# Node pass: h split at column 96, with the tails of two tiles in one transpose

## The diff under test

Each tile of h is split at column 96. The first 96 columns (`HEAD`) are transposed as before, and a row of ones below them in `hta` carries the bias. The other 64 columns of two neighbouring tiles lie side by side in a new buffer, `h_tail`, which a third relu instruction of ScalarE fills from the normalised values; one transpose then serves two tiles, and leaves the tail of one in partitions 0 to 63 and that of the other in partitions 64 to 127 of `htb`. The weights of the tail are loaded into both halves. The products of two tails follow one another in the program, each with 64 rows, into different banks of PSUM: tiles 0 and 2 now lie in one bank, 1 and 3 in the other.

```diff
+HEAD = S0 + V0
...
@@ -175,7 +176,8 @@
         rstd = sb("rstd", [P, 2, G], F32)
         eps = sb("eps", [P, 1], F32)
         hta = sb("hta", [P, 2, W], F32)
-        htb = sb("htb", [P, 2, W], F32)
+        htb = sb("htb", [P, 2, W // 2], F32)
+        h_tail = sb("h_tail", [P, 2, G, S0], F32)
 
 
         et = sb("et", [KE, 2, W], BF16)
@@ -517,9 +520,12 @@
         def _(act):
 
             act.wait_ge(s_zero, 1)
-            for to, rows in rows_in_order(wta, wtb, wu[0:D, :]):
-                act.dma_start(to, rows).then_inc(s_wuload, 16)
-            act.dma_start(wtb[V0:V0 + 1, :], bu.rearrange("(o n) -> o n", o=1)).then_inc(s_wuload, 16)
+            vec = wu[S0:D, :].rearrange("(c i) n -> c i n", i=3)
+            act.dma_start(wta[0:S0, :], wu[0:S0, :]).then_inc(s_wuload, 16)
+            act.dma_start(wta[S0:HEAD, :], vec[:, 0, :]).then_inc(s_wuload, 16)
+            act.dma_start(wta[HEAD:HEAD + 1, :], bu.rearrange("(o n) -> o n", o=1)).then_inc(s_wuload, 16)
+            for n in range(4):
+                act.dma_start(wtb[V0 * n:V0 * (n + 1), :], vec[:, 1 + n % 2, :]).then_inc(s_wuload, 16)
 
             def deviation(b):
                 act.wait_ge(s_var, b.g + 1)
@@ -536,13 +542,18 @@
                 nc.scalar.activation(h_s[:, b.slot, :, S0:D].rearrange("p g (i c) -> p g i c", i=3),
                                      z_s[:, b.par, :, S0:D].rearrange("p g (c i) -> p g i c", i=3),
                                      ACT.Relu).then_inc(s_h, 1)
+                if after(b.g, 2):
+                    act.wait_ge(s_ht_ps, b.g - 1)
+                nc.scalar.activation(h_tail[:, b.par, :, :].rearrange("p g (i c) -> p g i c", i=2),
+                                     z_s[:, b.par, :, S0:D].rearrange("p g (c i) -> p g i c", i=3)[:, :, 1:3, :],
+                                     ACT.Relu).then_inc(s_tail, 1)
 
             def copy_transposed(b):
                 act.wait_ge(s_ht_ps, b.g + 1)
                 if after(b.g, 2):
                     act.wait_ge(s_base_ps, b.g - 1)
-                nc.scalar.activation(hta[:, b.par, :], ps[:, b.par, :], ACT.Copy)
-                nc.scalar.activation(htb[0:V0, b.par, :], ps[0:V0, 2, :], ACT.Copy).then_inc(s_ht, 1)
+                nc.scalar.activation(hta[0:HEAD, b.par, :], ps[0:HEAD, b.par, :], ACT.Copy)
+                nc.scalar.activation(htb[:, b.par, :], ps[:, 2, 0:W // 2], ACT.Copy).then_inc(s_ht, 1)
                 act.wait_ge(s_et_ps, b.g + 1)
                 if after(b.g, RING):
                     act.wait_ge(s_est[b.slot2], b.turn * 16)
@@ -675,24 +686,23 @@
         def _(dve):
             v = nc.vector
 
-            v.memset(wtb[:, :], 0.0).then_inc(s_zero, 1)
+            v.memset(wta[:, :], 0.0).then_inc(s_zero, 1)
             for m in (wub[:, :, :], wmtb[:, :, :], bmc[:, :]):
                 last = v.memset(m, 0.0)
             last.then_inc(s_zero, 1)
             v.memset(bias_b[:, :, :], 0.0)
             v.memset(ones_b[:, :], 0.0)
-            for m, value in ((htb[:, :, :], 0.0), (perm_a[:, :], 0.0), (perm_b[:, :], 0.0), (eps[:, :], EPS)):
+            for m, value in ((hta[HEAD:HEAD + 1, :, :], 1.0), (perm_a[:, :], 0.0), (perm_b[:, :], 0.0), (eps[:, :], EPS)):
                 last = v.memset(m, value)
             last.then_inc(s_prep, 1)
             dve.wait_ge(s_const, 6)
             dve.wait_ge(s_prep, 1)
-            v.memset(htb[V0:V0 + 1, :, :], 1.0)
             for row in (0, V0, S0):
                 v.memset(ones_b[row:row + 1, :], 1.0)
 
             dve.wait_ge(s_const, 9)
             v.tensor_copy(perm_a[0:S0, 0:S0], ident[0:S0, 0:S0])
-            for m, r0, i3 in ((perm_a, S0, 0), (perm_a, S0 + V0, 1), (perm_b, 0, 2)):
+            for m, r0, i3 in ((perm_a, S0, 0), (perm_b, 0, 1), (perm_b, V0, 2), (perm_b, S0, 1), (perm_b, HEAD, 2)):
                 last = v.tensor_copy(m[r0:r0 + V0, S0:D].rearrange("r (c i) -> r i c", i=3)[:, i3, :],
                                      ident[r0:r0 + V0, r0:r0 + V0])
             last.then_inc(s_prep, 1)
@@ -740,7 +750,7 @@
             def normalise(b):
                 dve.wait_ge(s_rstd, b.g + 1)
                 if after(b.g, 2):
-                    dve.wait_ge(s_h, b.g - 1)
+                    dve.wait_ge(s_tail, b.g - 1)
                 for t in range(G):
                     last = v.tensor_scalar(z_s[:, b.par, t, :], x_s[:, b.slot, t, :], mv[:, b.par, t, 0:1],
                                            rstd[:, b.par, t:t + 1], ALU.subtract, ALU.mult)
@@ -749,9 +759,9 @@
             def add_base(b):
                 dve.wait_ge(s_base_ps, b.g + 1)
                 for j in range(2):
-                    last = v.tensor_tensor(x_s[:, b.slot, 2 * j:2 * j + 2, :],
+                    last = v.tensor_tensor(x_s[:, b.slot, j::2, :],
                                            ps[:, 3 + 2 * b.par + j, 0:2 * D].rearrange("p (a b) -> p a b", a=2),
-                                           x_s[:, b.slot, 2 * j:2 * j + 2, :], ALU.add)
+                                           x_s[:, b.slot, j::2, :], ALU.add)
                 last.then_inc(s_base, 1)
 
             pass_over_nodes(dve, (statistics, 0), (invert, 1), (aggregate, 0), (normalise, 1), (add_base, 4))
@@ -870,9 +880,11 @@
                 if after(b.g, 1):
                     pe.wait_ge(s_ht, b.g)
                 for t in range(G):
-                    nc.tensor.transpose(ps[:, b.par, P * t:P * (t + 1)], h_s[:, b.slot, t, 0:P], ident[:, :])
-                for t in range(G):
-                    last = nc.tensor.transpose(ps[0:V0, 2, P * t:P * (t + 1)], h_s[:, b.slot, t, P:D], ident[:, :])
+                    nc.tensor.transpose(ps[0:HEAD, b.par, P * t:P * (t + 1)], h_s[:, b.slot, t, 0:HEAD], ident[:, :])
+                pe.wait_ge(s_tail, b.g + 1)
+                for n in range(2):
+                    last = nc.tensor.transpose(ps[:, 2, P * n:P * (n + 1)],
+                                               h_tail[:, b.par, 2 * n:2 * n + 2, :].rearrange("p a k -> p (a k)"), ident[:, :])
                 last.then_inc(s_ht_ps, 1)
                 pe.wait_ge(s_ep, b.g + 1)
                 if after(b.g, 1):
@@ -886,10 +898,23 @@
                 pe.wait_ge(s_ht, b.g + 1)
                 if after(b.g, 2):
                     pe.wait_ge(s_base, b.g - 1)
-                for t in range(G):
-                    o = ps[:, 3 + 2 * b.par + t // 2, D * (t % 2):D * (t % 2 + 1)]
-                    mm(o, hta[:, b.par, P * t:P * (t + 1)], wta[:, :], start=True, stop=False)
-                    last = mm(o, htb[:, b.par, P * t:P * (t + 1)], wtb[:, :], start=False, stop=True)
+                def head(t, start):
+                    o = ps[:, 3 + 2 * b.par + t % 2, D * (t // 2):D * (t // 2 + 1)]
+                    return mm(o, hta[0:HEAD + 1, b.par, P * t:P * (t + 1)], wta[0:HEAD + 1, :], start=start, stop=not start)
+
+                def tail(t, start):
+                    o = ps[:, 3 + 2 * b.par + t % 2, D * (t // 2):D * (t // 2 + 1)]
+                    rows, n = slice(S0 * (t % 2), S0 * (t % 2 + 1)), t // 2
+                    return mm(o, htb[rows, b.par, P * n:P * (n + 1)], wtb[rows, :], start=start, stop=not start)
+
+                for t in (0, 1):
+                    head(t, True)
+                for t in (0, 1):
+                    tail(t, False)
+                for t in (2, 3):
+                    tail(t, True)
+                for t in (2, 3):
+                    last = head(t, False)
                 last.then_inc(s_base_ps, 1)
 
             pass_over_nodes(pe, (product, 2), (transposes, 0))
```

More of the change, by code:

```diff
@@ L147, in tp_message_passing @@
         perm_a = sb("perm_a", [P, D], F32)
-        perm_b = sb("perm_b", [V0, D], F32)
+        perm_b = sb("perm_b", [P, D], F32)
         src_i = sb("src_i", [P, NB, G], I32)
@@ L231, in tp_message_passing @@
         s_h = sem("node_relu")
+        s_tail = sem("node_relu_tail")
         s_ht_ps = sem("node_transposed")
@@ L708, in _ @@
             last.then_inc(s_tables, 1)
-            dve.wait_ge(s_wuload, 80)
+            dve.wait_ge(s_wuload, 112)
             v.tensor_tensor(wta[:, :], wta[:, :], perm_a[:, :], ALU.add)
-            v.tensor_tensor(wtb[0:V0, :], wtb[0:V0, :], perm_b[:, :], ALU.add).then_inc(s_wt, 1)
+            v.tensor_tensor(wtb[:, :], wtb[:, :], perm_b[:, :], ALU.add).then_inc(s_wt, 1)
             dve.wait_ge(s_const, 12)
```

## What the kernel has to compute

```python
h = relu(layernorm(x))                        # 50,000 x 160
tp = tensor_product(h[dst], edge_attr, W1, W2, W3, W4)
agg = segment_sum(tp @ Wm + bm, src, num_segments=50000)
out = x + h + concat([h, agg], axis=-1) @ Wu + bu
```

## Where the time went without the edit

| | |
|---|---|
| time of the profiled execution | 1879.62 us |
| its span | 1877.9 us |
| node pass (read from the busy times of the engines) | about 20 to 385 us of the span |
| busy in 200 to 250 us: TensorE, VectorE, ScalarE, GpSimd | 48.38, 45.46, 36.91, 26.09 of 50 us |
| granted TensorE clock there; at 400 to 420 us, between the passes | 1.00; 0.50 |
| DMA engines busy and bytes moved, 90 to 100 us | 1.02, 395 GB/s |
| the same, 110 to 120 us | 1.02, 383 GB/s |
| the same, 200 to 250 us | 0.97, 312 GB/s |
| the same, 250 to 300 us | 0.94, 313 GB/s |

### Its profile

How to read it: one execution, slowest core, us unless ns; L and a number is a source line. 1 busy time by engine, 2 the same in 40 slices (tenths; PEclk the granted TensorE clock), 3 DMA queues, 4 the chain that set the end, 5 groups by cost and what they waited for, 6 DMA issues and landing times.

```text
span 1877.9 us, 44630 instructions
## 1 busy us (share of the span) xinstructions
PE 1765.4 (94%) x13148; PEld 1059.7 (56%) x13148; DVE 1770.5 (94%) x3374; ACT 1276.0 (68%) x2554; POOL 1343.0 (72%) x1392
## 2 busy tenths in 40 slices
PE   5999999959999999999999999999999999999995
PEld 5888888824455544555544555445554455554452
DVE  8899999839999999999999999999999999999994
ACT  5777777746766677767677676776667776767761
POOL 4455555436878788878888878888878888888874
PEclk9999999969999999999999999999999999999998
DMA  5899999745665556655566555565555665556652
GB/s 189 314 362 313 314 312 313 265 123 113 127 125 122 117 122 127 124 123 119 117 129 124 126 117 117 126 126 125 121 117 122 128 125 122 118 118 128 125 120 23
DMA packets 198775, 290.84 MB, mean 155 GB/s; under 512 B 40833, under 2 KB 123308, under 8 KB 198746
## 3 DMA queue, kind: packets, MB, share of 16 engines
q1 hardware_dynamic: 123256, 226.13, 37.4%
q0 software_dynamic: 75264, 64.28, 25.7%
q10 hardware_dynamic: 226, 0.10, 0.0%
HBM read 107.10 MB, written 106.17 MB: 114 GB/s over the span
## 4 chain that ended last, share of the span: by engine, by line
PE 39%; ACT 36%; issue 12%; DVE 8%; SPq 2%; DMA 1%; DVEq 0%; ACTq 0%; POOL 0%; POOLq 0%
ACT operand L593 10%; ACT operand L604 10%; DVE prod L792 6%; PE ps L1013 6%; PE ps L1012 6%; PE ps L938 5%; PE ps L948 5%; PE ps L873 3%; ACT ht_raw L587 3%; ACT tp L628 3%; ACT prod L536 3%; PE ps L1015 3%; PE ps L1018 3%; PE ps L1016 3%; ACT htb L545 2%
## 5 line engine op out<-in xcount | busy, mean ns | idle before, releaser
L470 POOL DMA_INDIRECT out_rows<-dd_s,row_slot x392 | 628.3, 1603 | 137.7 <-issue 123.9
L785 DVE TENSOR_TENSOR prod<-operand,ps 128x5120 f32<-128x5120 f32 x98 | 537.1, 5481 | 24.4 <-DMA operand<-ht_raw 24.4
L460 POOL DMA_INDIRECT hg<-h_dram,dst_slot x392 | 402.6, 1027 | 125.3 <-issue 118.0
L790 DVE TENSOR_TENSOR prod<-operand,ps 128x1024 f32<-128x1024 f32 x294 | 357.8, 1217 | 2.4
L792 DVE TENSOR_TENSOR prod<-operand,ps 128x1024 f32<-128x1024 f32 x294 | 357.0, 1214 | 0.0
L961 PE MATMUL ps<-prod,w1c 128*32 128x512 f32 x1568 | 356.8, 597 | 0.0
L961 PE MATMUL ps<-prod,w2c 128*32 128x512 f32 x1568 | 269.0, 592 | 0.0
L604 ACT ACTIVATE operand<-ht_raw 32x512 f32<-32x512 f32 x392 | 245.9, 627 | 5.9
L948 PE MATMUL ps<-et,rep 96*128 96x512 bf16 x784 | 227.3, 386 | 13.3 <-DVE prod L785 10.0
L593 ACT ACTIVATE operand<-ps 32x512 f32<-32x512 f32 x392 | 231.8, 591 | 5.8
L620 ACT ACTIVATE m_s<-ps 128x320 f32<-128x320 f32 x196 | 85.7, 437 | 184.2 <-PE ps L1013 184.2
(11 more groups left out here) (130 smaller groups left out, 3841.5 us busy)
## 6 DMA issues: line engine op xcount, KB each, us to landing
operand<-ht_raw SPq DMA_DIRECT2D x1176, 64.0 KB
h_dram<-prod SPq DMA_DIRECT2D x49, 640.0 KB, 5.6
out_rows<-prod SPq DMA_DIRECT2D x49, 640.0 KB, 3.6
src_rep<-srcf_dram SPq DMA_DIRECT2D x98, 256.0 KB
prod<-in_x SPq DMA_DIRECT2D x27, 640.0 KB, 7.1
prod<-in_x SPq DMA_DIRECT2D x22, 560.0 KB, 5.1
et_dram<-et_w SPq DMA_DIRECT2D x49, 192.0 KB, 5.7
et<-et_dram SPq DMA_DIRECT2D x98, 96.0 KB
```

The lines of the kernel that those rows point to most:

```text
L460: pool.indirect_dma_start(out=hg[:, q, t, :], out_offset=None, in_=h_dram, in_offset=bass.IndirectOffsetOnAxis(ap=dst_slot[:, q, t:t + 1], ...
L470: pool.indirect_dma_start(out=out, out_offset=bass.IndirectOffsetOnAxis(ap=row_slot[:, q, t:t + 1], axis=0), in_=dd_s[:, q, t, :], in_offs ...
L785: last = v.tensor_tensor(prod[:, q, f:f + 10, :].rearrange("p (j n) w -> p j n w", j=2), op[:, None, XS:XS + 5, :].to_broadcast(shape), ba ...
L790: v.tensor_tensor(prod[:, q, f:f + 2, :], op[:, XV + i3:XV + i3 + 1, :].to_broadcast([P, 2, W]), banks, ALU.mult)
```

## On the chip

The kernel now needs 1.4% less time.

The changed kernel took 1853.61 us (median of four runs, 1851.43 to 1854.77) against 1880.36 us: 26.7 us less, a ratio of 0.9855 with a 95% interval of 0.9838 to 0.9872.

A forecast was written before the change was run, and what follows sets the result against it. The loop relu, transposes, copies was taken to bound the node pass, VectorE after the change; 98 blocks x 0.25 us give 24 us at most, less a little for weight loads and DMA: 21 us less, 1859 us, range 1854 to 1874.

The forecast's parts named there:

- which loop sets the pace before: Node pass: relu, transposes, copies set the 3.66 us block; TensorE 97% busy, hardly shorter; VectorE waits 0.25 us a block.
- VectorE sets the pace after: Node pass after the change: VectorE's work stays the same, about 3.40 us a block, so only its waiting can go.
- The turns of ScalarE and TensorE: Node pass after the change: ScalarE's loop estimated at about 3.3 us a block, TensorE's at about 3.2.
- the size of VectorE's wait: Node pass: VectorE waits 10.3/41 = 0.25 us a block for the product, the only time that can be gained.
- 98 x 0.25 = 24 us at most: Node pass: 98 blocks, each losing VectorE's 0.25 us of waiting, as the upper limit of the gain.
- two additional weight loads and for the DMA queues: A little taken off the 24 us for weight loads at the start and DMA queues 95% busy, leaving 21.
- the two products at a time: TensorE in the node pass: four tail products counted as two slots of 0.27 us, 0.54 us less a block.
- The forecast's slow case: Node pass: TensorE, with gaps, gets half clock for some ten blocks, about 3 us each, giving about 1889 us; slower: 0.05.

## Looking back

### Why the prediction was right in direction and too small in size

**The main cause.** The kernel became 26.7 us faster because the tails of two tiles share a transpose and a copy. Before, a block took 3.66 us, the time of one turn of relu on ScalarE, transposes on TensorE, and copies back on ScalarE. With nothing but half of the tail's copy and two of its four transposes taken out of the old kernel, it took 1850.5 us instead of the 1880.2 measured beside it, at 3.308 us a block, exactly the changed kernel's. Half the copy alone gave 1864.2 us and 3.454 us a block.

**Right: which loop sets the pace before.** It was named as relu, transposes, copies, with VectorE waiting and TensorE hardly shorter. With two of the eight products left out (two slots of 0.27 us) the old kernel took 1877.5 us instead of 1879.9, still 3.65 us a block. With lighter statistics on VectorE it took 1877.6 us. Either cut was worth 0.1%. TensorE's own turn appeared when the copy was halved: 3.45 us.

**Right: VectorE sets the pace after.** In the steady part of the changed kernel VectorE shows no wait, at 3.31 us a block. The same lighter statistics there gave 1846.3 us, 7.3 us less, most of it while VectorE made up for late loads; the steady block went to 3.268 us, with VectorE waiting for the product again. The turns of ScalarE and TensorE had been estimated at 3.3 and 3.2 us.

**The step that failed: the size of VectorE's wait.** The sum was "98 x 0.25 = 24 us at most", with 0.25 us from the list of waits and so 3.40 us for VectorE's own turn. The turn is 3.31 us. It can be read in the old trace where VectorE catches up after a late load (additions at 79.88 and 83.19 us), and the wait is worth 3.66 - 3.31 = 0.35 us. The list counts idle time from the shown end of the last instruction, but without a wait the next one starts 0.09 us before that end.

The 98 was mis-sized as well, to the other side: the first 24 blocks gained nothing, as loads come late there in both kernels and, in the profiled execution, the clock fell for a while. 73 blocks at 0.35 make 26 us; the trace has 27.4 for them, as the last seven, where the pass runs out, gain 4.1 us together. That 98 x 0.25 and 73 x 0.35 come so near to each other is luck. From the 24 us a further 3 were taken off for two additional weight loads and for the DMA queues, which brought the forecast to 21. No run shows these two costs: the 2.5 us that the profiled execution lost up to block 24 hold 1.9 us of half clock.

**Mis-sized without consequence: the two products at a time.** Four tail products were counted as two slots, 0.54 us less. They do overlap: 0.75 us for the four instead of 1.09 in sequence. But whenever TensorE changes between the full height and the two halves, there is a gap of 0.17 to 0.18 us in its weight loads, twice a block, and all products together take 2.25 us instead of 2.40. The Trainium skill, TensorEngine Tiling (Array Packing), "Key Properties", says that changing the tiling mode drains the engine; the gaps agree, and they go when all products have full height (one such wait of the 97-row products in every 15 blocks instead of in each). With full-height products the changed kernel took 1852.75 us instead of 1853.61, so the overlap brings no time here: TensorE's turn stays under VectorE's either way.

**The fears.** DMA queues that are busy the whole time were not the limit in the steady part: at 344 to 351 GB/s, against 313 before, no engine waited for a load there. The forecast's slow case, TensorE at half clock, was priced at some ten blocks and about 3 us for each. It did appear, but for some 10 us of the pass: one turn of TensorE took 5.65 us there, 2.3 more than the steady 3.31, and two of VectorE's blocks took 1.9 us more in all.

### What to carry to other kernels

Find the closed loop first, that is, the engines that wait for one another in turn, and take from it whatever is cheap. Here a copy of half the columns and two fewer transposes gave the whole gain, and two matmuls at a time, on an engine that was 97% busy, gave none. Read an engine's own turn where it catches up without waiting, start to start; VectorE's listed idle time was too short by the 0.09 us by which neighbouring instructions overlap. And count only the blocks in which the loop, not the loads, sets the pace.

### What the runs showed of the hardware that was not expected

An engine can look full and have slack: with two products left out, TensorE's busy time at 200 to 250 us fell from 48.38 to 41.55 us of 50 and the block's time stayed at 3.65 us. Conversely TensorE was busy 50.00 us of 50 once the copy was halved, and the block was shorter, 3.45 us.

Changing between 97-row and 64-row products left gaps of 0.17 to 0.18 us in the weight loads, and the 97-row products beside the change took 0.09 and 0.10 us longer. So four matmuls in two pairs saved 0.15 us over all products instead of 0.54.

In the profiled execution of the changed kernel TensorE stood 3.7 us for a relu held up by a late load, and its granted clock fell to 0.50, the 1.2 GHz level, where it stayed from 82 to 91 us. TensorE's transposes of two blocks that follow one another, and the window between (busy times, clock, DMA share, GB/s):

```profile
83.06 1.09 PE L883 MATMUL ps<-ident,prod 128*96 128x128 f32 x4 [3.72 <-ACT prod L542]
...
88.71 1.06 PE L883 MATMUL ps<-ident,prod 128*96 128x128 f32 x4
```

```profile
84.00:90.00 6.00, 6.00 (x30) 5.22 (x29) 5.23 (x23) 3.06 (x8) 1.73 (x5) 0.50 1.01 395
```

From 83.06 to 88.71 are 5.65 us, and two of VectorE's blocks took 4.14 and 4.38 us there instead of 3.3. The clock came back to 1.00 by 92 us, with TensorE busy throughout from 83 us on.
